# One-hot matrices of two edge stages made and turned in bf16, with a float32 copy made by ScalarE

## The chip, the cores and the metric

The kernel runs on one core of one Trainium2 chip. The metric is the device time of one execution in microseconds (us). The time before is the median of three runs.

## The reference, cut to what matters

Four layers in a row work on 3125 nodes with 256 features each and 50000 edges. Two of them are graph layers, and the change touches the edge part of each:

```python
# layer 1: attention over edges (8 heads of 32)
e = leaky_relu(el[src] + er[dst], 0.2)
e = exp(e - m[dst]);  s = segment_sum(e, dst)
out = segment_sum(feat[src] * (e / s[dst]), dst)
# layer 3: messages over edges
h = concat([x[row], x[col]])
msgs = silu(h @ W1.T + b1) @ W2.T + b2
agg = segment_sum(msgs, row) / count
```

Between them and after them lie a slice attention and a mixture of experts, which the change leaves alone.

## The kernel before, in words

The kernel is one program of phases, each with an instruction stream written by hand for every engine and with semaphores between the streams. The edges are sorted by node and cut into 416 pieces of up to 128 edges, so that all edges of a piece belong to one tile of 128 nodes. Four pieces are a batch (`BATCH`), eight batches are the body of a loop (`BSETS`, 32 slots), and there are 13 bodies, so 104 batches. The first and the last body are written out with fixed addresses; the 11 between are a loop with register arithmetic.

`gat_edges` (the attention stage) does for each batch:

- SyncE (L894 to L905) loads the records of each piece. GpSimd (L913) issues one indirect gather per piece, which brings 128 rows of 256 float32; it works as far ahead as the 32 slots let it.
- VectorE makes `places`, the node's place in its tile for every edge (`find_places`, L928), and from it the one-hot matrices `hot` with one comparison of `iota` with `places` for all four pieces (`one_hots`, L937, 128x512 float32).
- TensorE turns the four one-hots into PSUM (`turn`, L1083), ScalarE copies them out (`copy_turned`, L1046), and TensorE multiplies them with the small table `el_er` (`expand`, L1094), which spreads one value per node over its edges.
- VectorE makes the scores in three small steps (`scores`, L948, L955, L959), ScalarE takes their exponential (`weights`, L1055), and VectorE weighs the gathered rows (`weigh_rows`, L969, twice per batch).
- TensorE multiplies `hot` with the weighed rows (`multiply`, L1104), one piece after the other into four banks of PSUM, and VectorE adds each bank to the accumulator (`add_sum`, L980).

VectorE's order in a step c of the loop is: load the four tile numbers of batch c-2 into registers (`tiles`, L983), one-hots of batch c+2, then four times an addition for batch c-2, each followed by a part of the scores of c+1, then the weighing of batch c around `find_places` of c+3. TensorE's order is: load the tile numbers (L1108), expand c+1, turn c+2, multiply c-1. Each product waits for the addition that frees its bank (L1103).

`message_edges` (the message stage) has the same form: gathers at L1573, tile numbers at L1627 and L1719, one-hots in two halves of 128x256 (L1599) between the additions (L1624), turned at L1696 and copied by ScalarE at L1668, an expansion with 256 columns (L1705), the sum with the gathered rows on VectorE (`add_rows`, L1613, twice per batch), Silu on ScalarE (L1680), and the product (L1715).

Of the kernel before, what the change touches and what calls it, by code (L numbers as in the profile page):

```python
# [19 lines left out]
P = 128  # L20
# [33 lines left out]
BF = mybir.dt.bfloat16  # L54
# [817 lines left out]
def gat_edges(k):  # L872
# [4 lines left out]
    with ctx:  # L877
        acc = sb("acc", [P, NT * W])
        rec, rows = sb("rec", [P, SLOTS, RW], I32), sb("rows", [P, SLOTS, D])
        hot, hot_t = sb("hot", [P, SLOTS, P]), sb("hot_t", [P, 2, BATCH, P])  # L880
        places = sb("places", [P, 2, BATCH])
# [6 lines left out]
        started, loaded, step_sem = sem("started"), sem("loaded"), sem("step")  # L888
        placed, hot_made, hot_turned, hot_copied, expanded, scored, shifted, raised, weighted, exp_done, multiplied, added = (
# [3 lines left out]
        with nc.Block() as block:  # L893
# [24 lines left out]
            def _(dve):  # L918
                step = Steps(dve, step_sem)
                dve.sem_inc(weighted, SLOTS)  # L920
                step(nc.vector.memset(acc[:], 0.0))
# [117 lines left out]
            def _(act):  # L1039
                def copy_turned(g, c):  # L1040
# [16 lines left out]
                def body(g, first, last):  # L1057
                    if first:
                        copy_turned(0, 0)
                        copy_turned(0, 1)  # L1060
                        weights(0, 0)
                    for c in range(BSETS):
# [6 lines left out]
                        elif not last:  # L1069
                            weights(g + 1, 0)  # L1070

# [3 lines left out]
            def _(pe):  # L1075
                def turn(g, c):
# [5 lines left out]
                    for n in range(BATCH):  # L1082
                        last = nc.tensor.transpose(k.ps[:, c % 2, bass.ts(n, P)], hot[:, c * BATCH + n, :], k.ident[:])  # L1083
# [1505 lines left out]
```

## Time and profile before

| what | value |
|---|---|
| median of 3 runs | 2477.31 us (2474.38 to 2480.9) |
| the profiled execution, its own time | 2470.59 us |
| its span, first to last instruction | 2468.9 us |
| busy share of the span | PE 74%, DVE 70%, POOL 58%, PE weight load 56%, ACT 23% |
| attention stage, first to last gather start | 407.8 to 942.6 us |
| message stage, first to last gather start | 1353.8 to 1876.9 us |
| granted TensorE clock, mean of the span | 0.855 of full speed |

A row of the profile names a line of the kernel (L937), the engine (PE TensorE's products, PEld its weight loads, DVE VectorE, ACT ScalarE, POOL GpSimd, SP SyncE), the operation, and output<-input. An engine name with a q (DVEq, PEldq) is that engine's instruction queue: the loads of registers, register arithmetic and waits that it handles itself. Such time isn't counted as busy and shows as a gap whose releaser is given as "issue", or as whichever engine signalled last.

### The profile page before, as it was taken

The numbers are of one execution on the slowest core, as the hardware profiler recorded it, in microseconds if no ns is written. First come the engines' busy times: TensorE is split into PE (matmuls) and PEld (weight loads), VectorE is DVE, ScalarE is ACT, GpSimd is POOL, SyncE is SP. The second block draws the span as 40 slices with busy tenths as digits, with TensorE's granted clock in tenths as the row PEclk, the third lists the DMA queues.
The fourth block names the chain that finished last, engine by engine and source line by source line (L and its number), as shares of the span: only waits on it lengthen the run. The fifth ranks groups of instructions, "written<-read, shape, count | busy, mean of one in ns | idle before, by whom it ended". The sixth has DMA issues, their size and how long they took to land. (4 is left out here: it accounts for less than half of the span.)

```text
span 2468.9 us, 50159 instructions
## 1 busy us (share of the span) xinstructions
PE 1822.0 (74%) x10697; PEld 1382.9 (56%) x10698; DVE 1739.3 (70%) x4095; ACT 556.9 (23%) x983; POOL 1428.8 (58%) x1496
## 2 busy tenths in 40 slices
PE   3939823888888883498727888888885999158993
PEld 2418722655555562265613666666663676158993
DVE  6988893777777777688335676777766566776664
ACT  1200000111111110122101333333331222116662
POOL 0057776777777772577763777777774110307881
PEclk8969965888888886599769999999998999568997
DMA  3102203444444442100001444334434000332225
GB/s 106 40 14 105 75 1 103 110 110 111 109 110 109 111 108 30 39 1 1 1 11 58 107 107 105 104 105 105 105 105 82 1 0 0 99 111 78 85 85 185
DMA packets 218842, 186.94 MB, mean 76 GB/s; under 512 B 152970, under 2 KB 182924, under 8 KB 218510
## 3 DMA queue, kind: packets, MB, share of 16 engines
q0 software_dynamic: 58624, 126.32, 18.4%
q1 hardware_dynamic: 157000, 56.55, 9.2%
q10 hardware_dynamic: 3142, 3.20, 0.4%
q8 instruction: 31, 0.51, 0.1%
q14 instruction: 45, 0.37, 0.1%
HBM read 160.22 MB, written 25.70 MB: 75 GB/s over the span
## 5 line engine op out<-in xcount | busy, mean ns | idle before, releaser
L1573 POOL DMA_INDIRECT p_rows<-tab_msg_rows,p_rec x416 | 397.6, 956 | 162.3 <-issue 125.8
L913 POOL DMA_INDIRECT p_rows<-tab_gat_rows,p_rec x416 | 409.3, 984 | 139.9 <-issue 125.2
L177 POOL DMA_INDIRECT tab_rec_src<-p_pair,p_place x392 | 405.7, 1035 | 137.8 <-issue 114.8
L1104 PE MATMUL banks<-p_msg,p_hot 128*128 128x264 f32 x832 | 315.9, 526 | 6.1 <-DVE p_acc L980 6.1
L1705 PE MATMUL banks<-large,p_hot_t 128*128 x832 | 210.1, 396 | 91.2 <-DVE p_msg L1613 82.1
L1624 DVE TENSOR_TENSOR large<-large,banks 128x257 f32 x416 | 173.8, 418 | 137.7 <-issue 114.3
L1705 PEld LDWEIGHTS banks<-large,p_hot_t 128*128 128x128 f32 x832 | 151.6, 192 | 148.8 <-issue 132.2
L1104 PEld LDWEIGHTS banks<-p_msg,p_hot 128*128 128x128 f32 x832 | 182.4, 248 | 93.1 <-DVE p_acc L980 59.1
L1715 PE MATMUL banks<-p_msg,p_hot 128*128 128x257 f32 x832 | 200.2, 383 | 4.1 <-DVE large L1624 4.1
L980 DVE TENSOR_TENSOR p_acc<-p_acc,banks 128x264 f32 x416 | 177.7, 427 | 32.3 <-issue 5.3
L1094 PEld LDWEIGHTS banks<-el_er,p_hot_t 128*128 128x128 f32 x832 | 107.4, 201 | 123.8 <-issue 123.4
L1046 ACT COPY p_hot_t<-banks 128x512 f32<-128x512 f32 x104 | 60.9, 585 | 470.3 <-PE banks L1083 239.9
L1094 PE MATMUL banks<-el_er,p_hot_t 128*128 x832 | 115.7, 266 | 67.9 <-issue 64.7
L1715 PEld LDWEIGHTS banks<-p_msg,p_hot 128*128 128x128 f32 x832 | 149.8, 191 | 23.8 <-ACT p_msg L1680 4.2
L1613 DVE TENSOR_TENSOR p_msg<-banks,p_rows 128x512 f32<-128x512 f32 x208 | 141.0, 687 | 19.5 <-DMA p_rows<-tab_msg_rows,p_rec 14.9
L836 PE MATMUL banks<-p_digits,p_hot_scans 128*128 128x104 bf16 x2352 | 121.2, 212 | 33.0 <-DVE p_el L646 17.6
L1680 ACT ACTIVATE p_msg<-p_msg 128x1024 f32<-128x1024 f32 x104 | 109.9, 1057 | 153.0 <-DVE p_msg L1613 151.7
L969 DVE TENSOR_TENSOR p_msg<-p_rows,p_msg 128x512 f32<-128x512 f32 x208 | 141.3, 684 | 3.5 <-DMA p_rows<-tab_gat_rows,p_rec 3.5
L836 PEld LDWEIGHTS banks<-p_digits,p_hot_scans 128*128 128x128 bf16 x2352 | 111.5, 99 | 43.8 <-DVE p_el L646 28.0
L2120 POOL DMA_INDIRECT p_rows<-tab_xn_rows,p_take x64 | 65.8, 1028 | 109.2 <-DVE p_take L2264 90.0
L937 DVE TENSOR_TENSOR p_hot<-iota,p_places 128x512 f32<-128x512 f32 x104 | 72.1, 694 | 77.4 <-issue 43.4
L1083 PE MATMUL banks<-ident,p_hot 128*128 128x128 f32 x416 | 70.3, 294 | 57.6 <-DVE p_hot L937 57.5
(467 smaller groups left out, 3864.3 us busy)
## 6 DMA issues: line engine op xcount, KB each, us to landing
p_low<-tab_low_rows SPq DMA_DIRECT2D x14, 896.0 KB
p_rec<-tab_rec_gat SPq DMA_DIRECT2D x416, 9.0 KB
p_rows<-tab_gat_rows,p_rec POOLq DMA_INDIRECT x416, 2.8
p_rec<-tab_rec_src SPq DMA_DIRECT2D x416, 1.0 KB
p_rows<-tab_msg_rows,p_rec POOLq DMA_INDIRECT x416, 2.7
tab_rec_src<-p_pair,p_place POOLq DMA_INDIRECT x392
p_w_l<-in_e_w SPq DMA_DIRECT2D x8, 512.0 KB, 8.8
p_w<-in_e_w SPq DMA_DIRECT2D x8, 512.0 KB
```

Source lines behind the costliest of these rows:

```text
L177: nc.gpsimd.indirect_dma_start(table[0:EP, :], bass.IndirectOffsetOnAxis(ap=place[:, s, j:j + 1], axis=0), pair[:, s, j, :], None).then_in ...
L836: last = nc.tensor.matmul(k.ps[:, g, bass.ts(n, WIDE)], hot[:, s, q, bass.ts(g * PICK + n, P)], digits[:, a, q, :], start=q == 0 and a == ...
L913: nc.gpsimd.indirect_dma_start(rows[:, s, :], None, t["gat_rows"][:, :], bass.IndirectOffsetOnAxis(ap=rec[:, s, 0:1], axis=0)).then_inc(ro ...
L969: nc.vector.tensor_tensor(msg[:, c, n:n + 2, 0:D].rearrange("p a (h d) -> p a h d", d=HD), rows[:, s:s + 2, :].rearrange("p a (h d) -> p a ...
L980: nc.vector.tensor_tensor(sums, sums, k.ps[:, 4 + n, 0:W], ALU.add).then_inc(added, 1)
L1094: last = nc.tensor.matmul(k.ps[:, 2 + c % 2, bass.ts(n, H1)], hot_t[:, c % 2, n, :], k.el_er[:, bass.ds(tile[n] * (2 * H1) + H1, H1)], sta ...
L1104: nc.tensor.matmul(k.ps[:, 4 + n, 0:W], hot[:, c * BATCH + n, :], msg[:, c, n, :], start=True, stop=True).then_inc(multiplied, 1)
L1573: nc.gpsimd.indirect_dma_start(rows[:, s, :], None, t["msg_rows"][:, :], bass.IndirectOffsetOnAxis(ap=rec[:, s, 0:1], axis=0)).then_inc(ro ...
L1613: last = nc.vector.tensor_tensor(msg[:, c % 2, 2 * h:2 * h + 2, 0:D], k.ps[:, 2 + h, :].rearrange("p (a b) -> p a b", b=D), rows[:, s0:s0 ...
L1624: nc.vector.tensor_tensor(sums, sums, k.ps[:, 4 + n, 0:W], ALU.add).then_inc(added, 1)
L1705: last = nc.tensor.matmul(k.ps[:, 2 + n // 2, bass.ts(n % 2, D)], hot_t[:, c % 2, n, :], k.source_part[:, bass.ds(tile[n] * D, D)], start= ...
L1715: nc.tensor.matmul(k.ps[:, 4 + n, 0:W], hot[:, c * BATCH + n, :], msg[:, c % 2, n, :], start=True, stop=True).then_inc(multiplied, 1)
```

## The change

In both stages VectorE no longer writes `hot`. It compares a bf16 copy of `iota` with one column of `places` at a time, so four `tensor_scalar` instructions of 128x128 in place of one `tensor_tensor` of 128x512 (attention) or two of 128x256 (messages), into a new bf16 tile `small_hot` with room for four batches. TensorE turns `small_hot` with a bf16 identity into the same banks of PSUM, read as bf16, and ScalarE widens these to float32 as it copies them out. A new ScalarE step `widen` copies each batch of `small_hot` into the float32 `hot`, which the products read as before. The writing of `small_hot` waits for the turn and the widening of four batches earlier, the widening waits for the products of eight batches earlier, which VectorE waited for before, and each `multiply` waits for the widening of its batch. Two small conversions at the start of each stage make the bf16 copies. The diff for the attention stage:

```diff
+        small_hot = sb("small_hot", [P, 4, BATCH, P], BF)
+        iota_s, ident_s = sb("iota_s", [P, P], BF), sb("ident_s", [P, P], BF)
...
+                step(nc.vector.tensor_copy(iota_s[:], k.iota[:]))
+                nc.vector.tensor_copy(ident_s[:], k.ident[:]).then_inc(narrowed, 1)
...
                 def one_hots(g, c):
-                    B, s0 = g * BSETS + c, c * BATCH
-                    if not (isinstance(g, int) and g == 0):
-                        dve.wait_ge(multiplied, (B - BSETS + 1) * BATCH)
+                    B = g * BSETS + c
+                    if not (isinstance(g, int) and g == 0 and c < 4):
+                        dve.wait_ge(hot_turned, B - 3)
+                        dve.wait_ge(hot_widened, B - 3)
                     dve.wait_ge(placed, B + 1)
-                    nc.vector.tensor_tensor(hot[:, s0:s0 + BATCH, :],
-                                            k.iota[:].unsqueeze(1).to_broadcast([P, BATCH, P]),
-                                            places[:, c % 2, :].unsqueeze(2).to_broadcast([P, BATCH, P]),
-                                            ALU.is_equal).then_inc(hot_made, 1)
+                    for n in range(BATCH):
+                        last = nc.vector.tensor_scalar(small_hot[:, c % 4, n, :], iota_s[:], places[:, c % 2, n:n + 1], None,
+                                                       ALU.is_equal)
+                    last.then_inc(hot_made, 1)
...
-                    nc.scalar.copy(hot_t[:, c % 2, :, :], k.ps[:, c % 2, :].rearrange(
+                    nc.scalar.copy(hot_t[:, c % 2, :, :], k.ps[:, c % 2, :].bitcast(BF)[:, 0:BATCH * P].rearrange(
                         "p (a b) -> p a b", b=P)).then_inc(hot_copied, 1)
+                def widen(g, c):
+                    B = g * BSETS + c
+                    act.wait_ge(hot_made, B + 1)
+                    if not (isinstance(g, int) and g == 0):
+                        act.wait_ge(multiplied, (B - BSETS + 1) * BATCH)
+                    nc.scalar.copy(hot[:, c * BATCH:(c + 1) * BATCH, :], small_hot[:, c % 4]).then_inc(hot_widened, 1)
...
                     if first:
                         copy_turned(0, 0)
                         copy_turned(0, 1)
+                        widen(0, 0)
                         weights(0, 0)
+                        widen(0, 1)
...
                             weights(g + 1, 0)
+                        if c < BSETS - 2:
+                            widen(g, c + 2)
+                        elif not last:
+                            widen(g + 1, c + 2 - BSETS)
...
-                        last = nc.tensor.transpose(k.ps[:, c % 2, bass.ts(n, P)], hot[:, c * BATCH + n, :], k.ident[:])
+                        last = nc.tensor.transpose(k.ps[:, c % 2, :].bitcast(BF)[:, bass.ts(n, P)], small_hot[:, c % 4, n, :], ident_s[:])
...
                 def multiply(g, c):
                     B = g * BSETS + c
+                    pe.wait_ge(hot_widened, B + 1)
                     pe.wait_ge(weighted, (B + 1) * BATCH + SLOTS)
```

The message stage is changed in the same way. There `one_hots` is still called for two pieces at a time (two `tensor_scalar` each, with the same waits each time), and ScalarE's order in a step is copy of the turned batch c+1, `widen` of c+1, Silu of c.

## Rows read from the trace of the kernel before

**Rows 1.** The page's first line.

```profile
span 2468.9 us, 50159 instructions
```

**Rows 2.** Windows: stretch, length; busy PE, PEld, DVE, ACT, POOL; clock; DMA share, GB/s.

```profile
510.00:900.00 390.00, 338.23 (x1524) 231.04 (x1523) 306.74 (x840) 62.14 (x154) 297.15 (x305) 0.83 0.43 110
1394.00:1840.00 446.00, 370.74 (x1780) 297.18 (x1779) 316.60 (x801) 145.88 (x179) 338.14 (x354) 1.00 0.40 105
```

**Rows 3.** One line's instructions: the gathers of both stages, ns min/median/max.

```profile
L913 POOL DMA_INDIRECT p_rows<-tab_gat_rows,p_rec x416: 942/946/1446, 407.8 to 942.6; - x139
...
L1573 POOL DMA_INDIRECT p_rows<-tab_msg_rows,p_rec x416: 942/946/1193, 1353.8 to 1876.9; - x139
```

**Rows 4.** Timeline of VectorE, one attention batch: start us, duration us, instruction.

```profile
635.74 0.69 DVE L937 TENSOR_TENSOR p_hot<-iota,p_places 128x512 f32<-128x512 f32 x1 [0.74 <-PE banks L1104]
636.35 0.42 DVE L980 TENSOR_TENSOR p_acc<-p_acc,banks 128x264 f32 x1
636.76 0.22 DVE L948 TENSOR_TENSOR p_score<-p_rec,banks 128x64 f32<-128x64 f32 x1
...
638.32 0.43 DVE L980 TENSOR_TENSOR p_acc<-p_acc,banks 128x264 f32 x1
...
640.77 0.69 DVE L937 TENSOR_TENSOR p_hot<-iota,p_places 128x512 f32<-128x512 f32 x1 [0.74 <-issue]
```

**Rows 5.** Timeline of TensorE, the same batch.

```profile
635.67 1.05 PE L1094 MATMUL banks<-el_er,p_hot_t 128*128 x8
636.58 0.63 PE L1083 MATMUL banks<-ident,p_hot 128*128 128x128 f32 x4
...
640.70 1.05 PE L1094 MATMUL banks<-el_er,p_hot_t 128*128 x8 [1.19 <-issue]
```

**Rows 6.** One line's instructions: queue work, VectorE's tile numbers and its wait.

```profile
L983 DVEq FUSED_REGOPS  x493: 53/183/210, 424.6 to 954.9; - x165
...
L983 DVEq TENSOR_LOAD <-tile_dst x104: 339/344/376, 424.2 to 953.3; - x104
...
L935 DVEq FUSED_REGOPS  x77: 59/59/64, 455.9 to 901.6; - x77
```

**Rows 7.** Timelines of GpSimd and VectorE in the attention stage.

```profile
616.03 0.94 POOL L913 DMA_INDIRECT p_rows<-tab_gat_rows,p_rec  x1 [0.30 <-issue]
...
623.60 1.44 POOL L913 DMA_INDIRECT p_rows<-tab_gat_rows,p_rec  x1 [0.31 <-issue]
...
861.79 0.95 POOL L913 DMA_INDIRECT p_rows<-tab_gat_rows,p_rec  x1 [0.30 <-issue]
...
623.54 0.69 DVE L969 TENSOR_TENSOR p_msg<-p_rows,p_msg 128x512 f32<-128x512 f32 x1
```

**Rows 8.** Timeline of VectorE, message stage.

```profile
1601.54 1.28 DVE L1613 TENSOR_TENSOR p_msg<-banks,p_rows 128x512 f32<-128x512 f32 x2
...
1607.14 0.69 DVE L1613 TENSOR_TENSOR p_msg<-banks,p_rows 128x512 f32<-128x512 f32 x1 [0.37 <-DMA p_rows<-tab_msg_rows,p_rec]
...
1609.38 0.42 DVE L1599 TENSOR_TENSOR p_hot<-iota,p_places 128x256 f32<-128x256 f32 x1
...
1611.37 1.48 DVE L1613 TENSOR_TENSOR p_msg<-banks,p_rows 128x512 f32<-128x512 f32 x2
```

**Rows 9.** Groups of VectorE's instructions by form (count, busy us, mean ns).

```profile
L1599 DVE TENSOR_TENSOR p_hot<-iota,p_places 128x256 f32<-128x256 f32 x208 | 87.3, 421 | 0.1
...
L630 DVE TENSOR_SCALAR p_hot_scans<-p_low,p_near 128x3584 bf16<-128x3584 bf16 x28 | 30.8, 1145 | 0.0
```

**Rows 10.** Timelines in the earlier scattering stage: GpSimd, VectorE.

```profile
237.88 2.05 POOL L177 DMA_INDIRECT tab_rec_src<-p_pair,p_place  x1 [0.30 <-issue]
...
237.60 2.20 DVE L630 TENSOR_SCALAR p_hot_scans<-p_low,p_near 128x3584 bf16<-128x3584 bf16 x2
```

**Rows 11.** Groups of ScalarE by form: a copy from SBUF to SBUF.

```profile
L1342 ACT COPY p_piece<-large 128x512 f32 x25 | 13.5, 614 | 43.7 <-PE banks L1437 43.7
```

**Rows 12.** Timeline of TensorE in the look-up stage, bf16 products of 104 columns.

```profile
230.72 1.27 PE L836 MATMUL banks<-p_digits,p_hot_scans 128*128 128x104 bf16 x24 [1.73 <-DVE p_el L646]
```

More of the change, by code:

```diff
@@ L888, in gat_edges @@
         started, loaded, step_sem = sem("started"), sem("loaded"), sem("step")
+        hot_widened, narrowed = sem("hot_widened"), sem("narrowed")
         placed, hot_made, hot_turned, hot_copied, expanded, scored, shifted, raised, weighted, exp_done, multiplied, added = (
@@ L1075, in _ @@
             def _(pe):
+                pe.wait_ge(narrowed, 1)
                 def turn(g, c):
@@ L1544, in message_edges @@
         hot, hot_t = sb("hot", [P, SLOTS, P]), sb("hot_t", [P, 2, BATCH, P])
+        small_hot = sb("small_hot", [P, 4, BATCH, P], BF)
+        iota_s, ident_s = sb("iota_s", [P, P], BF), sb("ident_s", [P, P], BF)
         places = sb("places", [P, 2, BATCH])
@@ L1549, in message_edges @@
         row_landed = [sem(f"row_landed{s}") for s in range(SLOTS)]
+        hot_widened, narrowed = sem("hot_widened"), sem("narrowed")
         placed, hot_made, hot_turned, hot_copied, expanded, raised, silu_done, multiplied, added, prepared = (
@@ L1581, in _ @@
                 nc.vector.memset(acc[:], 0.0).then_inc(prepared, 1)
-                dve.wait_ge(prepared, 2)
+                nc.vector.tensor_copy(iota_s[:], k.iota[:]).then_inc(prepared, 1)
+                nc.vector.tensor_copy(ident_s[:], k.ident[:]).then_inc(narrowed, 1)
+                dve.wait_ge(prepared, 3)
                 def find_places(g, c):
@@ L1592, in one_hots @@
                 def one_hots(g, c, n):
-                    B, s = g * BSETS + c, c * BATCH + n
-                    if not (isinstance(g, int) and g == 0):
-                        dve.wait_ge(multiplied, (B - BSETS + 1) * BATCH)
+                    B = g * BSETS + c
+                    if not (isinstance(g, int) and g == 0 and c < 4):
+                        dve.wait_ge(hot_turned, B - 3)
+                        dve.wait_ge(hot_widened, B - 3)
                     dve.wait_ge(placed, B + 1)
-                    nc.vector.tensor_tensor(hot[:, s:s + 2, :], k.iota[:].unsqueeze(1).to_broadcast([P, 2, P]),
-                                            places[:, c % 2, n:n + 2].unsqueeze(2).to_broadcast([P, 2, P]),
-                                            ALU.is_equal).then_inc(hot_made, 1)
+                    for m in (n, n + 1):
+                        last = nc.vector.tensor_scalar(small_hot[:, c % 4, m, :], iota_s[:], places[:, c % 2, m:m + 1], None,
+                                                       ALU.is_equal)
+                    last.then_inc(hot_made, 1)
                 def add_rows(g, c):
@@ L1667, in copy_turned, with widen @@
                         act.wait_ge(expanded, B - 1)
-                    nc.scalar.copy(hot_t[:, c % 2, :, :], k.ps[:, c % 2, :].rearrange(
+                    nc.scalar.copy(hot_t[:, c % 2, :, :], k.ps[:, c % 2, :].bitcast(BF)[:, 0:BATCH * P].rearrange(
                         "p (a b) -> p a b", b=P)).then_inc(hot_copied, 1)
+                def widen(g, c):
+                    B = g * BSETS + c
+                    act.wait_ge(hot_made, 2 * (B + 1))
+                    if not (isinstance(g, int) and g == 0):
+                        act.wait_ge(multiplied, (B - BSETS + 1) * BATCH)
+                    nc.scalar.copy(hot[:, c * BATCH:(c + 1) * BATCH, :], small_hot[:, c % 4]).then_inc(hot_widened, 1)
                 def body(g, first, last):
@@ L1673, in body @@
                         copy_turned(0, 0)
+                        widen(0, 0)
                     for c in range(BSETS):
@@ L1678, in body @@
                             copy_turned(g + 1, 0)
+                        if c < BSETS - 1:
+                            widen(g, c + 1)
+                        elif not last:
+                            widen(g + 1, 0)
                         act.wait_ge(raised, g * BSETS + c + 1 + BSETS)
@@ L1687, in _ @@
                 pe.wait_ge(prepared, 1)
+                pe.wait_ge(narrowed, 1)
                 def turn(g, c):
@@ L1695, in turn @@
                     for n in range(BATCH):
-                        last = nc.tensor.transpose(k.ps[:, c % 2, bass.ts(n, P)], hot[:, c * BATCH + n, :], k.ident[:])
+                        last = nc.tensor.transpose(k.ps[:, c % 2, :].bitcast(BF)[:, bass.ts(n, P)], small_hot[:, c % 4, n, :], ident_s[:])
                     last.then_inc(hot_turned, 1)
@@ L1710, in multiply @@
                     B = g * BSETS + c
+                    pe.wait_ge(hot_widened, B + 1)
                     pe.wait_ge(silu_done, B + 1)
```

## The prediction

> **What bounds the kernel now.** The change touches two stages, so I read these and take the rest as fixed. The page gives the span [rows 1]; the times of the first and last gather give the stages, 534.8 us and 523.1 us long [rows 3]. The windows in mid-stage come next [rows 2]: GpSimd is busy 297.2 of 390 us in attention and 338.1 of 446 in messages, 76% in both, with TensorE at 0.83 of its full clock in the one and 1.00 in the other. A gather takes 0.946 us at the median [rows 3] and the next starts 0.30 us after its end [rows 7], so four gathers cannot take under 5.0 us. That is a floor of 520 us for 104 batches, and each stage lies close above it.
>
> In messages the gathers are the bound. VectorE's second addition of gathered rows waits for the rows: in one batch it stood idle 0.37 us for the DMA, in the next its pair took 1.48 us where a pair with nothing to wait for takes 1.28 [rows 8]. So VectorE needs some 4.8 us of a batch of 5.0 and is only 0.2 us from being the bound.
>
> In attention something else sets the pace. Gathers at 616.03 and 861.79 us are 192 gathers (six bodies) apart [rows 7], 1.280 us each: 5.12 us a batch, 0.12 over the floor. The rest shows in the timelines of one batch. From one-hot to one-hot VectorE takes 640.77 - 635.74 = 5.03 us [rows 4]. Two loops close there. The first runs through TensorE: the last addition of a batch starts at 638.32 and ends at 638.75, then TensorE's queue loads the tile numbers and the expansion runs from 640.70 to 641.75 [rows 4, 5], and the next scores follow it, as those at 636.76 followed the expansion that ended at 636.72. The second is VectorE's own: its queue loads the tile numbers (0.344 us, then four register operations of 0.183 each) [rows 6] while the engine stands idle 0.74 us, then the one-hots start. They hold the engine 0.61 us until the first addition, which holds it some 0.35 (0.42 less the overlap of 0.08 seen between 0.69 and 0.61), so the scores could start at 636.70; they start at 636.76 [rows 4]. **VectorE's own loop is only 0.06 us shorter than the one through TensorE: 4.97 against 5.03.**
>
> Last, the gathers and VectorE disturb each other. The gather at 623.60 took 1.44 us: the weighing of rows, which has two inputs in SBUF, had begun at 623.54 and ran to 624.23 [rows 7]. The gather ran 0.49 us long. So in attention VectorE holds back a GpSimd that would be faster.
>
> **The one-hots.** No row shows a bf16 `tensor_scalar` of 128x128. The nearest is L630, the same comparison with a column at 3584 elements: 1.145 us, and two in 2.20 [rows 9, 10], so the next starts 0.09 before the end. A `tensor_tensor` takes 0.694 us at 512 elements (0.69 in rows 4) and 0.421 at 256 [rows 9], so 1.07 ns per element and 0.15 us fixed. L630 at a quarter of that slope needs 0.96 us and leaves 0.19 fixed. One small instruction then takes 0.19 + 0.03 = 0.22 us, and I add 0.03, since the fixed part moves by as much with the slope. From start to start that is 0.25 - 0.09 = 0.16 us, so four take 0.65 against 0.61: +0.04 us per attention batch. In messages two halves go, each 0.34 from start to start, 0.68 in all: -0.03. Bounds: 0.10 us each (the fixed part alone, less overlap) gives -0.2 per batch; 0.25 (no overlap) gives +0.4.
>
> The Trainium skill ("VectorE: DVE Perf Modes", the section on the TRN2 errata) gives 58 cycles plus elements over speedup. By that, four small instructions take 0.38 us and the comparison of 512 takes 0.59, a saving of 0.2 us a batch; L630 doesn't bear the low fixed part out.
>
> **The waits.** `one_hots` waited for two semaphores and now waits for three. One more register operation of 0.059 us [rows 6] and the step after it make about 0.09 us in VectorE's queue, in attention right after the tile numbers, where the queue is what the engine waits for. Bounds 0.02 and 0.2. Behind the wait stand the batch's additions, the scores and the weighing. What is waited for is long done: the turn and the widening of a batch three steps back.
>
> VectorE's loop in attention becomes 4.97 + 0.04 + 0.09 = 5.10 us against 5.03 now: +0.07 x 104 = **+7.5 us**.
>
> **TensorE's turn.** Four float32 transposes take 0.63 us [rows 5]; 24 bf16 products of 104 columns take 1.27 us, 0.053 each [rows 12], against about 0.12 for each transpose (0.63, less the tail of the last, over four). That takes 0.25 us off per batch, 26 us of busy time a stage. The turn is in neither loop; it stands ahead of the products, which wait for VectorE's additions. It pays only where the clock is at half: I take **-1.5 us**, bounds 0 and -4. TensorE gets one more wait in `multiply`, hidden behind the additions.
>
> **ScalarE.** `widen` should cost like the copy of 128x512 from SBUF at 0.614 us [rows 11]; 104 x 0.614 = 64 us per stage. ScalarE is busy 62 of 390 us in attention and 146 of 446 in messages [rows 2] and gets to about 29% and 45%. In attention the new copy stands after the exponential and before a copy that waits anyway; in messages it fits between the turned copy and the Silu. Cost 0; if VectorE fell idle less there, it would show as Silu starting late. At the start of attention it delays the first exponential by 0.6 us, and the conversions cost about 0.4: **+1 us**.
>
> **The gathers.** L630 pushed a scatter to 2.05 us from about 0.95 [rows 10]: two instructions ran from 237.60 to 239.80, and it ended at 239.93. A small instruction can hold a gather only until its own end plus about 0.13. With four of them in 5 us I take 0.01 us per message batch, **+1 us**; in attention GpSimd has 0.1 us to spare. Bounds: nothing, and a push of 0.2 per batch in messages, 21 us.
>
> The Trainium skill ("SBUF — State Buffer", who interferes with whom) says that a VectorE instruction in a two-port mode and GpSimd block each other fully. The scatter of 2.05 us agrees.
>
> Sum: +7.5 - 1.5 + 1 + 1 = +8 us on the execution profiled, 2470.6 to 2478.6. The median before is 6.7 us above that execution, so the forecast is 2477.3 + 8 = **2485.3 us**.
>
> **Rivals.**
>
> - *Hidden, no change* (chance 0.25). The added wait costs 0.03 us or less, VectorE's loop stays under TensorE's 5.03, and messages stay with the gathers: 2477 to 2480. For it speaks that the queue is partly ahead of the engine; against it the idle 0.74 us before the one-hots, where it isn't. The point is 0.06 us more in VectorE's loop.
> - *Faster* (0.12). Small instructions at 0.10 us and no cost of the waits bring VectorE's loop to 4.8, and the quicker turn pulls in the batches at half clock. Then attention comes down from 5.12 a batch towards 5.06: -6 us, 2471. Against it: the loop through TensorE has no turn in it.
> - *The ports* (0.14). Four two-port instructions per batch push gathers, or are held by them, 0.15 to 0.2 us a batch in both stages: about 16 + 16 us on top, minus what the queue hides: 2500 to 2510.
> - *The clock* (0.03). In messages TensorE runs at full clock with 83% busy [rows 2]; it loses 0.25 of 5 us per batch. Were the clock to fall to 0.83 there as in attention, its expansion and products would pass 5.0 us: +50 us or more.
> - *The change doesn't do what it says* (0.02): the comparison runs at one element per 1.07 ns, 0.1 us more each. +0.4 us x 104 in attention and half of it in messages: about +60.
>
> **Chances.** The forecast has 0.44, with its own range of 2481 to 2492. A measurement of this kernel can tell 0.3%, or 7.4 us, from no change, so up to 2484.7 counts as the same. Of the forecast's 0.44 a third lies below that, 0.15, and 0.29 above. Faster by more than that takes all of the faster case at its best: 0.08. The same: 0.25 + 0.15 + 0.04 = 0.44. Slower: 0.29 + 0.14 + 0.03 + 0.02 = 0.48. The range from 2472 to 2503 holds the forecast, the hidden case, most of the faster case and half of the ports.
>
> **What would show it.** Right: groups of 416 `tensor_scalar` in each stage at about 0.25 us, 0.16 apart; VectorE's idle time before them up by 0.09; 5.1 us or more from batch to batch in attention; gathers in messages still 1.25 apart; transposes shorter; ScalarE's widening at 0.61 with nobody waiting. Wrong: an attention batch under 5.03, gathers over 0.95 in messages as a rule, or a granted clock below 1.0 there.

## The result, and the profile after

The changed kernel takes 2500.75 us at the median (2498.53 to 2501.91), beside 2475.85 (2473.37 to 2480.9) for the kernel before on the same chip: a ratio of 1.0097, 95% interval 1.0078 to 1.0115. That is 25 us slower, three times the 8 us forecast, and inside the range. Its profiled execution took 2501.91 us, 31 us more than the one of before (2470.59), so the traces have some 6 us more to explain than the runs: the profiled execution of before is 5.3 us below its median, that of the changed kernel 1.2 above.

The gathers of both stages in the changed kernel (ns min/median/max, first and last start), against [rows 3]:

```profile
L916 POOL DMA_INDIRECT p_rows<-tab_gat_rows,p_rec x416: 940/946/1467, 408.2 to 956.7; - x139
...
L1599 POOL DMA_INDIRECT p_rows<-tab_msg_rows,p_rec x416: 942/946/2032, 1389.2 to 1909.2; - x139
```

The attention stage issues its last gather 14 us later than before, and the message stage begins 35 us later (1389.2 against 1353.8). The message stage itself goes from first to last gather in 520.0 us, where it took 523.1. So the loss is all in attention, and messages gained.

Windows of the changed kernel in mid-stage, columns as in [rows 2]:

```profile
510.00:900.00 390.00, 319.49 (x1404) 223.56 (x1402) 284.12 (x982) 92.60 (x211) 299.22 (x299) 0.79 0.43 108
1394.00:1840.00 446.00, 360.73 (x1778) 280.85 (x1777) 311.24 (x977) 193.46 (x268) 337.47 (x357) 0.99 0.41 106
```

In attention TensorE and VectorE are less busy than before, 319 and 284 us of 390 against 338 and 307. No engine has become the bound by work: something makes both stand still. VectorE's small comparisons in both stages and ScalarE's widening in attention, by form (count, busy us, mean ns, idle before and its releaser):

```profile
L944 DVE TENSOR_SCALAR p_small_hot<-p_iota_s,p_places 128x128 bf16<-128x128 bf16 x416 | 77.9, 263 | 114.1 <-issue 114.0
...
L1629 DVE TENSOR_SCALAR p_small_hot<-p_iota_s,p_places 128x128 bf16<-128x128 bf16 x416 | 88.0, 262 | 0.1
...
L1061 ACT CAST p_hot<-p_small_hot 128x512 f32<-128x512 bf16 x104 | 62.6, 602 | 0.0
```

The engine stood idle 114.1 us before the attention one-hots, all of it "issue", that is, waiting for its own queue. Before the change it was 77.4 us. The timeline of VectorE's one-hots in ten batches of the changed kernel shows where the 37 us more come from:

```profile
597.67 0.74 DVE L944 TENSOR_SCALAR p_small_hot<-p_iota_s,p_places 128x128 bf16<-128x128 bf16 x4 [0.82 <-issue]
602.79 0.74 DVE L944 TENSOR_SCALAR p_small_hot<-p_iota_s,p_places 128x128 bf16<-128x128 bf16 x4 [0.73 <-issue]
607.79 0.74 DVE L944 TENSOR_SCALAR p_small_hot<-p_iota_s,p_places 128x128 bf16<-128x128 bf16 x4 [0.72 <-issue]
613.15 0.74 DVE L944 TENSOR_SCALAR p_small_hot<-p_iota_s,p_places 128x128 bf16<-128x128 bf16 x4 [1.08 <-issue]
...
628.78 0.77 DVE L944 TENSOR_SCALAR p_small_hot<-p_iota_s,p_places 128x128 bf16<-128x128 bf16 x4 [1.15 <-issue]
636.81 0.74 DVE L944 TENSOR_SCALAR p_small_hot<-p_iota_s,p_places 128x128 bf16<-128x128 bf16 x4 [3.72 <-issue]
641.91 0.74 DVE L944 TENSOR_SCALAR p_small_hot<-p_iota_s,p_places 128x128 bf16<-128x128 bf16 x4 [0.82 <-issue]
```

An ordinary batch comes 5.00 us after the last (602.79 to 607.79) with 0.72 us of idle time, much as before [rows 4]. Two in eight idle some 0.35 us longer than before (1.08, 1.15). Once in eight batches it is 3.72 us, and from one-hot to one-hot 8.03. That batch is the one in which the loop branches back. In the kernel before it idles 1.14 us:

```profile
620.52 0.69 DVE L937 TENSOR_TENSOR p_hot<-iota,p_places 128x512 f32<-128x512 f32 x1 [1.14 <-issue]
```

In the records of VectorE's queue the next instruction follows the branch 0.27 us later in the kernel before and 2.97 us later (median of the ten times that the loop branches back) in the changed one. The profile shows nothing that is waited for there.

The queue list of the page names what goes on meanwhile (packets, MB, share):

```profile
q14 instruction: 97, 0.79, 0.1%
```

Before:

```profile
q14 instruction: 45, 0.37, 0.1%
```

This queue brings instructions, 8192 bytes in nearly every packet. Counted by their times in the trace, 8 of its packets fell between 420 and 1000 us before, none of them between 484 and 910; now 60 do, about five for each turn of the loop all the way through. In the turn shown, VectorE's queue stands still from its branch at 632.1 us to 634.9; one packet starts at 633.1, within that time, and the next at 636.0, before the one-hots. **The reading: VectorE's loop body is fetched again at each turn, and the queue waits for it.** A packet doesn't say for which engine it is, so this picture alone doesn't show it; the experiments below move the pause and the packets about together.

### The profile page after: what moved, and what is told of

Read it like the earlier page. It is cut to its first block and busy times, and to the rows that moved or that the text cites. A ratio compares the mean times of both kernels' runs of the same rounds, so it can differ in the third digit from the quotient of the medians.

```text
span 2500.1 us, 51373 instructions
## 1 busy us (share of the span) xinstructions
PE 1813.8 (73%) x10697; PEld 1369.2 (55%) x10698; DVE 1740.2 (70%) x4619; ACT 663.9 (27%) x1191; POOL 1435.5 (57%) x1496
## 5 line engine op out<-in xcount | busy, mean ns | idle before, releaser
L916 POOL DMA_INDIRECT p_rows<-tab_gat_rows,p_rec x416 | 417.5, 1004 | 145.4 <-issue 118.5
L1127 PE MATMUL banks<-p_msg,p_hot 128*128 128x264 f32 x832 | 327.7, 539 | 2.3 <-DVE p_acc L986 1.9
L1127 PEld LDWEIGHTS banks<-p_msg,p_hot 128*128 128x128 f32 x832 | 193.7, 260 | 95.2 <-DVE p_acc L986 55.9
L1760 PE MATMUL banks<-p_msg,p_hot 128*128 128x257 f32 x832 | 207.3, 391 | 4.0 <-DVE large L1654 4.0
L1116 PEld LDWEIGHTS banks<-el_er,p_hot_t 128*128 128x128 f32 x832 | 115.7, 215 | 117.8 <-issue 117.6
L1052 ACT CAST p_hot_t<-banks 128x512 f32<-128x512 bf16 x104 | 60.8, 585 | 446.1 <-PE banks L1105 424.9
L1116 PE MATMUL banks<-el_er,p_hot_t 128*128 x832 | 124.3, 277 | 70.1 <-issue 66.6
L1760 PEld LDWEIGHTS banks<-p_msg,p_hot 128*128 128x128 f32 x832 | 149.5, 192 | 25.6 <-issue 4.7
L944 DVE TENSOR_SCALAR p_small_hot<-p_iota_s,p_places 128x128 bf16<-128x128 bf16 x416 | 77.9, 263 | 114.1 <-issue 114.0
L1698 ACT CAST p_hot_t<-banks 128x512 f32<-128x512 bf16 x104 | 60.9, 585 | 201.8 <-PE banks L1740 149.6
```

The lines of the kernel that those rows point to most:

```text
L916: nc.gpsimd.indirect_dma_start(rows[:, s, :], None, t["gat_rows"][:, :], bass.IndirectOffsetOnAxis(ap=rec[:, s, 0:1], axis=0)).then_inc(ro ...
L1116: last = nc.tensor.matmul(k.ps[:, 2 + c % 2, bass.ts(n, H1)], hot_t[:, c % 2, n, :], k.el_er[:, bass.ds(tile[n] * (2 * H1) + H1, H1)], sta ...
L1127: nc.tensor.matmul(k.ps[:, 4 + n, 0:W], hot[:, c * BATCH + n, :], msg[:, c, n, :], start=True, stop=True).then_inc(multiplied, 1)
L1760: nc.tensor.matmul(k.ps[:, 4 + n, 0:W], hot[:, c * BATCH + n, :], msg[:, c % 2, n, :], start=True, stop=True).then_inc(multiplied, 1)
```

## The experiments

One table for all runs, worked out from the records of each profiled execution. The length is from the first gather to the last addition; the turn is the mean time of eight batches in mid-stage; n is the number of VectorE's instructions for each turn of the loop, those of its queue and the computing ones together (the text calls them queue instructions); the pause is the time from its branch to its next queue instruction; held is 416 times what the mean gather takes over 0.946 us. The last columns are the page's count for the instruction queue and the timed ratio.

```
                        attention                           messages                      q14  ratio to before
kernel                  length  turn   n    pause held us   length n    pause held us
before                  549.5   41.00  333  0.27  15.8      539.0  324  0.31  4.1         45
after                   583.9   44.81  360  2.97  24.0      535.6  345  0.25  1.0         97  1.0097
e1 attention only       582.6   44.65  360  2.92  21.9      540.0  324  0.29  5.1         96  1.0108
e2 messages only        550.8   41.23  333  0.27  16.6      536.4  345  2.87  1.1         96  0.9977
e3 before, padded       588.1   45.09  365  2.89  29.1      540.9  324  0.29  5.6         96  1.0122
e4 one comparison       557.9   42.25  336  0.27  21.4      536.7  345  2.84  1.2         98  0.9976
e5 after, no tests      537.8   40.13  296  0.27   4.6      534.7  281  0.29  1.0         44  0.9916
e6 before, no tests     582.7   44.21  269  0.29  49.7      536.0  260  0.27  2.6         42  1.0103
e7 after, moved         556.5   41.71  360  0.29  16.2      536.4  345  2.97  1.1         98  1.0003
e8 e4, turned twice     557.1   42.08  336  0.27  18.0      536.1  345  2.90  1.0         97  0.9972
e9 e4, no tests         570.8   43.54  272  3.63  38.9      534.8  281  3.17  2.1        145  1.0058
e10 before, PE no tests 572.8   42.92  333  0.27  39.0      540.6  324  0.31  5.8         46  1.0078
```

Read the pauses and the q14 column together. Where no loop stands still, the count is 42 to 46; where one does, 96 to 98; where both do (e9), 145. There is no exception in twelve kernels.

**e1 and e2: each stage's part alone.** The diff of the change, applied to `gat_edges` alone and to `message_edges` alone.

> The change in the attention stage alone; messages as before. In the changed kernel VectorE's queue stood still for 2.8 us after the branch of each loop body in attention (0.2 before), and instructions were loaded all through that stage (q14), where before none were. Theory A (the loop body has grown from 333 to 360 queue instructions and is fetched anew each turn): the attention stage takes its 13 to 15 us more in gathers and ends 34 us later, total +27 to +34 us over the kernel before. Theory B (contention of two-port comparisons with the gathers): the same here, but then part of it comes from messages too, and this kernel is 5 us or more faster than the changed one. Theory C (my forecast's terms, +7 us here): total +6 to +10.

> The change in the message stage alone. Theory A: that stage keeps its loop in the instruction store (324 to 345 queue instructions, no load in the trace) and is bound by the gathers; the long one-hot comparisons no longer hold gathers back, so gathers lose less than the 4.1 us of before: total -2 to -4 us. Theory B: +3 us or more, gathers over 0.95 us as a rule.

e1 gave 2505.2 us, ratio 1.0108 (1.009 to 1.0126); e2 gave 2469.34, ratio 0.9977 (0.9965 to 0.9988). So attention loses and messages gain some 5 us, a little more than e2's theory A had. The surprise is that in e2 the message loop pauses 2.87 us at each turn, which that theory had ruled out, and the kernel is faster all the same. VectorE in e2's message stage:

```profile
1598.68 1.44 DVE L1620 TENSOR_TENSOR p_msg<-banks,p_rows 128x512 f32<-128x512 f32 x2
1604.43 0.42 DVE L1631 TENSOR_TENSOR large<-large,banks 128x257 f32 x1 [4.31 <-issue]
...
1607.09 1.29 DVE L1620 TENSOR_TENSOR p_msg<-banks,p_rows 128x512 f32<-128x512 f32 x2 [0.24 <-PE banks L1737]
...
1611.40 1.28 DVE L1620 TENSOR_TENSOR p_msg<-banks,p_rows 128x512 f32<-128x512 f32 x2
...
1615.66 1.28 DVE L1620 TENSOR_TENSOR p_msg<-banks,p_rows 128x512 f32<-128x512 f32 x2
```

After standing idle 4.31 us VectorE goes from batch to batch in 4.31 and 4.26 us, while the gathers bring one only every 5.0. Within a few batches it has caught up. In attention its loop takes 5.0 us at best, the same as four gathers, so nothing lost is ever made up.

**e3: the kernel before with a longer loop and nothing else.** Four additions to semaphores that nobody reads, in VectorE's queue in each attention batch, beside the additions:

```diff
+                            if n == 1:
+                                for m in range(4):
+                                    dve.sem_inc(pads[m % 2], 1)
```

> The kernel before, with four idle semaphore increments a step added to VectorE's attention loop (32 a body, so about 365 queue instructions where it had 333), placed where the queue waits for the additions anyway. Nothing else is changed: float32 one-hots, no widening. Theory A: the queue stands still 2.5 us or more at each turn of the loop, instructions are loaded all through the stage, total +20 to +32 us. Theories B and C: no change within 3 us.

2509.1 us, ratio 1.0122 (1.01 to 1.0143), 33 us more by the medians, just past theory A's 20 to 32. No bf16, no new wait, no work for any other engine, and yet the whole loss and more. The timeline of e3's one-hots:

```profile
625.81 0.69 DVE L938 TENSOR_TENSOR p_hot<-iota,p_places 128x512 f32<-128x512 f32 x1 [0.85 <-issue]
...
631.22 0.69 DVE L938 TENSOR_TENSOR p_hot<-iota,p_places 128x512 f32<-128x512 f32 x1 [1.09 <-PE banks L1108]
...
639.23 0.69 DVE L938 TENSOR_TENSOR p_hot<-iota,p_places 128x512 f32<-128x512 f32 x1 [3.71 <-issue]
```

3.71 us, where the changed kernel had 3.72. So what the instructions do has no part in it. Their number is not parted from their place here: the first body, written out ahead of the loop, has the padding too, so the loop has 365 instructions and also begins 32 later (in the changed kernel 36 later).

**e4: the changed kernel with a shorter attention loop.** One comparison into bf16 in place of four, all else as changed:

```diff
-                    for n in range(BATCH):
-                        last = nc.vector.tensor_scalar(small_hot[:, c % 4, n, :], iota_s[:], places[:, c % 2, n:n + 1], None,
-                                                       ALU.is_equal)
-                    last.then_inc(hot_made, 1)
+                    nc.vector.tensor_tensor(small_hot[:, c % 4],
+                                            iota_s[:].unsqueeze(1).to_broadcast([P, BATCH, P]),
+                                            places[:, c % 2, :].unsqueeze(2).to_broadcast([P, BATCH, P]),
+                                            ALU.is_equal).then_inc(hot_made, 1)
```

> The changed kernel, but attention's four comparisons are one tensor_tensor of 128x512 with bf16 output, so 24 queue instructions fewer a body (about 336), everything else as changed. Theory A: no standstill at the turn, the attention loop 5.1 to 5.2 us a batch, total -22 to -30 us against the changed kernel, so -3 to +4 against the kernel before. Theory B (two-port instructions against gathers): also faster, but the queue's standstill at the turn stays.

2471.61 us, ratio 0.9976 (0.9965 to 0.9987), 29 us under the changed kernel, as theory A had it. With 336 instructions the attention loop pauses 0.27 us again. The comparison is not a hair faster for its bf16 output:

```profile
L943 DVE TENSOR_TENSOR p_small_hot<-p_iota_s,p_places 128x512 bf16<-128x512 bf16 x104 | 72.1, 694 | 80.7 <-issue 80.6
```

694 ns, as in [rows 4]. The message loop, which the edit doesn't touch, now pauses 2.84 us where it paused 0.25 in the changed kernel: it has the same 345 instructions as there, but those of the attention loop ahead of it have become fewer. So the place matters as well as the length.

**e7: the changed kernel, moved.** The same 360 instructions, with 64 idle ones ahead of the stage:

```diff
+                for m in range(64):
+                    dve.sem_inc(pads[m % 2], 1)
```

> The changed kernel with 64 idle semaphore increments ahead of VectorE's attention loop, none in it: the loop keeps its 360 queue instructions and lies 64 further on in the program. In e2 and e4 the message loop stood still 2.85 us at the turn with the same 345 instructions with which it didn't in the changed kernel, so the place counts. If the place decides at 360 too, attention's standstill goes (total about -28 us); if 360 is too long at any place, it stays and the total is within 3 us of the changed kernel. The message loop (345) may turn either way, which costs nothing there. I hold the second for likelier, 2 to 1.

2475.18 us, ratio 1.0003 (0.9991 to 1.0014). The pause is gone (0.29 us), against what I held for likelier. So are the packets of the loop: none between 493 and 924 us. One-hots in e7:

```profile
628.83 0.74 DVE L947 TENSOR_SCALAR p_small_hot<-p_iota_s,p_places 128x128 bf16<-128x128 bf16 x4 [1.22 <-issue]
...
633.95 0.74 DVE L947 TENSOR_SCALAR p_small_hot<-p_iota_s,p_places 128x128 bf16<-128x128 bf16 x4 [0.82 <-issue]
...
638.95 0.74 DVE L947 TENSOR_SCALAR p_small_hot<-p_iota_s,p_places 128x128 bf16<-128x128 bf16 x4 [0.72 <-issue]
```

The first of these is the batch of the branch: 1.22 us of idle time in place of 3.72. Nothing inside the loop differs from the changed kernel. **To what the runs can tell, all of the 25 us come of the pauses, and these hang on where the loop lies in the program.** e7 is the change with the costs that the prediction looked at and without the one that it didn't: no difference that can be measured.

The place can be narrowed down from the traces, after the fact. Count VectorE's instructions up to each loop, a body that is repeated once only, and cut the count into blocks of 128. Then all 24 loops of the twelve kernels fall in order: those whose body touches three blocks don't pause, those that touch a fourth do. The changed kernel's attention loop (360 instructions, beginning 66 into a block) reaches to 426 and pauses; e7's (360, beginning at 2) ends at 362 and doesn't; e9's, with 272, begins at 118, reaches to 390 and pauses. Where the blocks begin was fitted, one number for each stage, and these places hold to within a few instructions. Of the block lengths from 40 to 399, with any limit up to nine blocks, only 126 to 135 with a limit of three sort them all. The packets agree: away from the branch they come about 15 us apart in the changed kernel, in which VectorE's queue gets through some 130 instructions. No run was made to test this rule.

**e8: the clock.** The granted clock in the attention window fell from 0.83 to 0.79, so I asked whether an idler TensorE costs something there. e4 with each turn done twice:

```diff
-                    for n in range(BATCH):
+                    for n in (*range(BATCH), *range(BATCH)):
```

> e4 with attention's four bf16 transposes issued twice, so that TensorE is about as busy with turning as before. In e4 attention was 8 us longer than before in the profile (42.25 us a body in place of 41.00) and TensorE was at full clock 54% of it in place of 63%. Clock theory: the lighter turn lets the clock fall more often; with the work doubled the full share is back at 0.60 or more and a body takes 41.6 or less, so total -3 to -8 us against e4. If the extra comes from the added wait on VectorE's queue, a body stays at 42.2 or grows by the longer turn, and the total is 0 to +6 against e4.

2468.85 us, ratio 0.9972 (0.9959 to 0.9985), beside 0.9976 for e4. TensorE was at full clock for 0.57 of the stage, in e4 for 0.54, and a turn of the loop took 42.08 us against 42.25. The clock hardly moved, nor did the time. This doesn't show that the clock matters; nor does it show that it doesn't, since it moved too little.

**e5 and e6: both kernels without the range tests.** Loading a tile number tests it against its range. The numbers are clamped where they are made, so the tests can go, and with them eight queue instructions of VectorE a batch (I had reckoned with four, hence 328 and 301 in the expectations where the loops have 296 and 269). The same edit at the four loads, L984 and its like, in the changed kernel (e5) and in the kernel before (e6):

```diff
-                        k.tile_dst[0:1, bass.ds(q, BATCH)], engines=(DVE,), min_val=0, max_val=NT - 1)[1]
+                        k.tile_dst[0:1, bass.ds(q, BATCH)], engines=(DVE,), min_val=0, max_val=NT - 1,
+                        skip_runtime_bounds_check_because="tile numbers are clamped to NT - 1 where they are made")[1]
```

> The changed kernel without the bounds checks on the tile numbers in both stages, on VectorE and TensorE: four SEQ_ASSERT fewer per batch and engine, so attention's VectorE loop has 328 queue instructions in place of 360. Fetch theory: the standstill at the turn (2.97 us) falls back to 0.3, attention is 35 us shorter or more, and total is 28 to 38 us under the changed kernel (the queue's chain of tile numbers also loses 4 x 0.08 us). If the standstill belongs to the new instructions or waits and not to the length, it stays, and only the chain's 0.3 us x 104 could be won.

> Control for it: the kernel before without these checks (301 queue instructions in the loop, no standstill to lose). Both loops that close within 0.06 us in attention (through TensorE and VectorE's own) run through a load of tile numbers, so each loses 0.3 us; then the gathers bound attention at 5.03 to 5.05 us a batch in place of 5.12: total -6 to -10 us. If the order of things in attention is otherwise (for instance TensorE's half clock), less than -3.

e5 gave 2454.8 us, ratio 0.9916 (0.99 to 0.9933), the best of all and 46 us under the changed kernel, more than the 28 to 38 expected. e6 gave 2501.06, ratio 1.0103 (1.0086 to 1.0119): **less work in the kernel before makes it 26 us slower**, where I had expected 6 to 10 us less. The pages give the attention gathers as (count, busy us, mean ns), in e6:

```profile
L913 POOL DMA_INDIRECT p_rows<-tab_gat_rows,p_rec x416 | 443.2, 1065 | 140.0 <-issue 125.2 <-DMA p_rec<-tab_rec_gat 14.7
```

and in e5:

```profile
L916 POOL DMA_INDIRECT p_rows<-tab_gat_rows,p_rec x416 | 398.1, 957 | 140.0 <-issue 125.3 <-DMA p_rec<-tab_rec_gat 14.7
```

The gathers are issued one after the other with 0.30 us between in both; in e6 they take 45 us more. The timelines of GpSimd and VectorE in e6 say why:

```profile
639.77 1.42 POOL L913 DMA_INDIRECT p_rows<-tab_gat_rows,p_rec  x1 [0.30 <-issue]
...
646.48 1.38 POOL L913 DMA_INDIRECT p_rows<-tab_gat_rows,p_rec  x1 [0.30 <-issue]
...
649.42 1.31 POOL L913 DMA_INDIRECT p_rows<-tab_gat_rows,p_rec  x1 [0.30 <-issue]
...
639.68 0.69 DVE L969 TENSOR_TENSOR p_msg<-p_rows,p_msg 128x512 f32<-128x512 f32 x1 [0.96 <-DMA p_rows<-tab_gat_rows,p_rec]
...
646.35 0.69 DVE L937 TENSOR_TENSOR p_hot<-iota,p_places 128x512 f32<-128x512 f32 x1
...
649.22 0.68 DVE L969 TENSOR_TENSOR p_msg<-p_rows,p_msg 128x512 f32<-128x512 f32 x1
```

The gather at 646.48 starts while the one-hots run (646.35 to 647.04) and ends at 647.86, 0.82 us after them; that at 649.42 starts within the weighing (649.22 to 649.90) and ends 0.83 us after it. It is as if a gather whose start is covered by an operation of VectorE with two inputs in SBUF had to wait for that operation before most of its work. VectorE now waits for the rows (0.96 <-DMA), that is, it is tied to the gathers, and its order puts such an operation upon a start again and again. In e5 it is tied to them as well:

```profile
641.06 0.95 POOL L916 DMA_INDIRECT p_rows<-tab_gat_rows,p_rec  x1 [0.30 <-issue]
...
640.18 0.69 DVE L975 TENSOR_TENSOR p_msg<-p_rows,p_msg 128x512 f32<-128x512 f32 x1 [0.58 <-DMA p_rows<-tab_gat_rows,p_rec]
640.85 0.76 DVE L944 TENSOR_SCALAR p_small_hot<-p_iota_s,p_places 128x128 bf16<-128x128 bf16 x4
```

The gather at 641.06 starts in the midst of the four small comparisons (640.85 to 641.61) and takes its 0.95 us. Small comparisons can hold a gather too, but each only for its own 0.25 us, and mostly that is too short to matter. A held one from the changed kernel: the last of the four comparisons ends at 718.24 us, the gather at 719.06, again 0.82 later, and that makes it only 0.06 us longer than others.

```profile
718.05 1.01 POOL L916 DMA_INDIRECT p_rows<-tab_gat_rows,p_rec  x1 [0.30 <-issue]
...
717.50 0.74 DVE L944 TENSOR_SCALAR p_small_hot<-p_iota_s,p_places 128x128 bf16<-128x128 bf16 x4 [1.14 <-issue]
```

In no run does a gather that starts under small comparisons alone take over 1.02 us. In the changed kernel's attention stage 65 gathers start so, and they are held 1.3 us in all; the 86 that start under the weighing alone are held 17.6.

**e9: is it the small comparisons?** e4 and the edit of e5 together, so that the one difference to e5 is a comparison of 128x512 for the four small ones.

> The changed kernel with one comparison of 128x512 per attention batch (two inputs in SBUF, bf16 out) in place of the four small ones, and without the tile numbers' range tests. It stands between the run that took the tests out of the changed kernel (gathers held by 5 us in all, attention 537.8 us long, ratio 0.992) and the one that took them out of the kernel before (gathers held by 50 us, attention 582.7, ratio 1.010). Theory A, the long comparison with two inputs is what puts VectorE onto the starts of the gathers: gathers held by 30 us or more, attention 560 to 585 us, ratio 1.000 to 1.010. Theory B, the small comparisons matter only by the time they take, and the turn in bf16 or the float32 copy on ScalarE is what made the other kernel fast: held by under 10 us, attention 538 to 543, ratio 0.991 to 0.994.

2490.94 us, ratio 1.0058 (1.0039 to 1.0077). The gathers are held 38.9 us, against 4.6 in e5, in 570.8 us of attention. That is within theory A's ranges: without the tests the edit from four small comparisons to one long costs some 36 us (2490.9 against 2454.8). The bf16 turn and ScalarE's copy, which e9 has too, aren't what made e5 fast. The time is all in held gathers: from first to last gather e9 takes 558.0 us and e5 523.7, and the 34.3 us between them are the difference of what is held. But most of it isn't held by the comparison itself. Of e9's 38.9 us, 8.4 fall on gathers that start under the long comparison alone and 27.8 on those under the weighing alone; in e5 it is 0.4 under the small comparisons and 4.3 under the weighing. So the edit also moved the weighing off the gathers' starts, and why it did isn't shown. One rival stands: e9's loops also pause, 3.6 and 3.2 us, and a pause moves VectorE about against the gathers. Its share in the 36 us isn't known; e6, which doesn't pause and has the long comparison too, holds its gathers even longer.

**e10: the tests out of TensorE's loads alone, in the kernel before.** The edit of e5 at L1109 and L1720 only.

> The kernel before without the range tests of the tile numbers on TensorE alone; VectorE keeps its own. Theory A, the prediction's two loops of nearly equal length: the loop through TensorE gets shorter than VectorE's own 4.97 us, so the period of an attention batch falls from about 5.12 by at most 0.06 and the rest of the way is barred by VectorE: body 40.5 to 41.0 us, attention 543 to 550 us, ratio 0.997 to 1.000. Theory B, the loop through TensorE alone is the bound and VectorE has room: body 40.1 to 40.3, attention 538 to 540, ratio 0.995. Theory C, as in the run without tests on both engines, VectorE moves onto the starts of the gathers: they are held by 30 us or more and the stage gets longer than 560 us.

2496.52 us, ratio 1.0078 (1.0061 to 1.0096); held 39.0 us, a turn of 42.92. Theory C. VectorE keeps every instruction of its own and yet comes closer to the gathers. From the start of the last gather of a batch to the second weighing of that batch it took 5.3 us before (median), and 3.0 here. So VectorE had been held back by the loop through TensorE, as the prediction had it. And a weighing lies on a start (642.97 to 643.66, the gather's end at 644.49):

```profile
643.19 1.30 POOL L913 DMA_INDIRECT p_rows<-tab_gat_rows,p_rec  x1 [0.31 <-issue]
...
642.97 0.69 DVE L969 TENSOR_TENSOR p_msg<-p_rows,p_msg 128x512 f32<-128x512 f32 x1
```

The kernel before owed its 41.00 us a turn, in part, to running a little late: 15.8 us held, against 39.0.

## Why the prediction was right, and where it wasn't

*The sign and the range* came out right, the size did not: +25 us in place of +8. Both were luck. The terms of the sum, as measured, come to about nothing (e7), and what made the kernel slower stood in no term and no rival. The range reached up to 2503 for the sake of half of *the ports*, which the runs don't bear out.

*The sum had no term for the supply of instructions.* That is the step that failed: a term put at nothing that cost 27 us in the traces. "The waits" and "the one-hots" counted what each added instruction costs in the queue and on the engine, and nothing for the loop body getting longer, from 333 to 360, and beginning later. At the place where it lies, that adds 2.7 us each time that the loop branches back, ten times, 27 us. The stage got 34 us longer, and e7's is 27 shorter than the changed kernel's. The shorter pauses of 0.35 us, two to a turn (1.08 and 1.15 above), would make some 7 us more, and e7 doesn't have them either, yet its stage is 7 us longer than before in the trace; so the terms can't be told apart to better than that. In the kernel before there was no such pause to see, and a forecast of it would have needed the count of instructions and the place. What in the fetching makes a fourth block cost a pause, the runs leave open. At 345 instructions the message loop paused in four kernels (e2, e4, e7, e8) and ran freely in the changed one; at 333 to 336 the attention loop never paused, and in e9 loops of 272 and 281 did, so length alone doesn't decide.

*What bounds attention* was seen only in part. The prediction had VectorE's loop through TensorE set the pace, which e10 bears out, and gave GpSimd 0.1 us a batch to spare, which it didn't have. Between its first gather and its last GpSimd was never idle beyond its 0.30 us: of the 534.8 us, 408.4 are gathers at work and 126.4 these gaps. What a batch takes over the floor is held gathers, 15.8 us in all. So the two ran at one pace, VectorE 5.2 us behind the gathers through the whole loop. In the changed kernel VectorE falls back from 7 us behind to 37, and its loop alone sets the stage's length.

*The one-hots* were priced right. One small comparison takes 250 ns at the median (forecast 0.25 us), the next starts 0.165 us after it (0.16), and the first addition starts 0.656 us after the first of them, where it was 0.609: +0.047 a batch (+0.04).

*The added wait* was priced too high. From the load of the tile numbers to the one-hots, the queue takes 1.68 us before. In e7 it takes 1.66 in five batches of eight and 1.74 or 1.75 in three, on average 0.01 more, not 0.09. The waits for two semaphores are 0.021 us and 0.040 us long in the queue, where the old one was 0.059 and 0.040.

*VectorE's loop against TensorE's.* With the two terms as measured VectorE's own loop is 4.97 + 0.05 + 0.01 = 5.03 us, level with the loop through TensorE, and the changed kernel's ordinary batch does take 5.00. So the +7.5 us should have been about zero, and e7 (1.0003) agrees: but for the fetching, the rival *hidden, no change* was the right one. In e7's one profiled execution attention was 7 us longer than before; the timed runs don't bear this out.

*TensorE's turn* got shorter (a transpose has a mean of 255 ns where it had 294 in attention, 222 where it had 277 in messages) and paid nothing that a run could tell. e8, which doubles it, costs nothing either.

*ScalarE* was right: widening takes 0.602 us in attention, 0.622 in messages (0.614 forecast), and the engine is never idle before it nor anyone late behind it.

*The gathers in messages* went the other way. I took +1 us; the held time fell from 4.1 to 1.0 us and the stage from 539.0 to 535.6. [Rows 10] show two long `tensor_scalar` instructions holding a scatter, and I carried that over to short ones. It is the comparison with two SBUF inputs that the change took away from the gathers' starts: of the 4.1 us, 3.8 were held on the 29 gathers that start under it alone. The one gather of 2032 ns is the first of the stage: it starts at 1389.22 us, under the memset of the accumulator (1384.92 to 1390.33), and this happens once.

*Messages' slack.* I gave VectorE 4.8 us of 5.0. Run free (e2) it takes 4.3. I read what VectorE took from batch to batch as work, less the idle time seen before one pair; the rest of its waiting, in small pieces, I hadn't looked up.

*The ports*, at 2500 to 2510, gives the measured time and is wrong: the changed kernel's gathers are held 24 us against 16 in the attention stage, and 1 against 4 in messages. *The clock* stayed at 0.99 in messages.

## What to carry to other kernels

A long unrolled loop has a cost that no instruction shows: count its queue instructions before adding to it, also those ahead of it, and look at the page's instruction queue and at the gap behind the branch; a few idle instructions ahead of the loop tell at once whether its place matters. Where another engine issues gathers, short comparisons with one SBUF input can be worth more than a long one with two, even at equal time, because each holds a gather for its own short time at most. And when an engine is made faster, ask where its operations will lie against the gathers once it has caught up with them: the kernel before lost 26 us by being relieved of the tests, and the changed one, against e7 without its pauses, gained 20.

## What the runs showed of the hardware that wasn't expected

- A loop in VectorE's queue can stand still 2.8 to 3.6 us each time that it branches back, with nothing to wait for, while some five instruction loads per turn go by. It did so with 272 to 365 instructions and didn't with 260 to 360, by where it lay. Blocks of 128 instructions, of which the body may touch three, sort all 24 loops here; that rule was fitted and not tested.
- A gather whose start falls under an operation of VectorE with two SBUF inputs ends about 0.82 us after that operation (0.81 to 0.84 in all twelve traces), so it is lengthened by up to 0.5 us. This held for all 1144 gathers where the operation had begun at least 0.05 us before and had over 0.17 us to go, and for none of the 77 where it had begun less than 0.03 us before. Operations that read one of their inputs from PSUM, as the additions do, don't hold gathers: of 4163 that start under these alone none took over 0.97 us. Small one-input comparisons hold them by the same 0.82 us, but the longest such gather took 1.02 us.
- A comparison of 128x512 with two inputs takes 694 ns into bf16 from a bf16 `iota`, as it does in float32: the width of the numbers bought nothing there (`places` stayed float32).
